# Zeroing the experts' regions in 34 fixed transfers along the recurrence, in place of 12 tails after the counts

### Which function is being tuned?

```python
# layer 0: GRU over 128 steps (batch 32, width 128), then a mixture of 12 experts
h      = gru(x, cond)                      # 4096 tokens
logits = (h @ Wr + br) / 1.5
top_val, top_idx = top_k(logits, 2)        # each token goes to 2 experts
x = x + shared_geglu(h) + sum_k softmax(top_val)[k] * expert[top_idx[k]](h)
# layer 1: tanh RNN over tokens' rows with the same state, then a quantized two-layer FFN
...
```

### What was edited?

SyncE zeroes rows j\*128 to j\*128+127 of all 12 regions in one transfer (1536 rows of 512 B, 786 KB), for j from 0 to 33, at most two in flight. The first 30 are issued behind the weight loads 2 to 31, the last 4 and the pad of 256 rows behind them. GpSimd's scatter of quad j waits until transfer j has landed. The transfers that depended on the counts, and VectorE's two instructions for them, are gone.

```diff
-        def zero_tails(eng, lo, hi):
-            tails = [eng.alloc_register(f"tail{e}") for e in range(lo, hi)]
-            eng.wait_ge(tail_ready, 1)
-            eng.load(tails, tail[0:1, lo:hi])
-            for e in range(lo, hi):
-                row = eng.snap(tails[e - lo], min_val=e * REGION, max_val=e * REGION + TOKENS)
-                eng.dma_start(slots_in[ds(row, T_ROWS), :].rearrange("(q a) n -> q a n", a=2), zeros[:, :, :])\
-                   .then_inc(zeroed, 16)
...
 # SyncE
+            def zero_rows(j):
+                if j >= 2:
+                    sp.wait_ge(zeroed[j % 2], 16 * (j // 2))
+                rows = slots_in[0:E * REGION, :].rearrange("(e r) n -> r e n", e=E)[j * P:(j + 1) * P]
+                sp.dma_start(rows, zeros[:, 0:1, :].to_broadcast([P, E, D])).then_inc(zeroed[j % 2], 16)
+
+            sp.wait_ge(consts, 7)
             for c in range(2, QUADS):
                 sp.wait_ge(w1_lo, c - 1)
                 load_weights(c)
-            sp.wait_ge(consts, 7)
+                zero_rows(c - 2)
+            for j in range(QUADS - 2, REGION // P):
+                zero_rows(j)
             sp.dma_start(slots_in[E * REGION:N_ROWS, :].rearrange("(q a) n -> q a n", a=2), zeros[:, :, :])\
-              .then_inc(zeroed, 16)
-            zero_tails(sp, 0, E // 2)
+              .then_inc(pad_zeroed, 16)
...
             sp.wait_ge(scattered, 16 * 2 * QUADS)
-            sp.wait_ge(zeroed, 16 * (E + 1))
+            for p in range(2):
+                sp.wait_ge(zeroed[p], 16 * (REGION // P // 2))
+            sp.wait_ge(pad_zeroed, 16)
...
 # GpSimd, send(j)
                 pool.wait_ge(h_tok_ready, j + 1)
+                pool.wait_ge(zeroed[j % 2], 16 * (j // 2 + 1))
...
 # ScalarE, after the last quad
-            act.wait_ge(consts, 7)
-            zero_tails(act, E // 2, E)
...
 # VectorE, once the counts are known
-            dve.tensor_tensor(tail_f[:, :], l_ps[0:1, count_at:count_at + E], region_at[0:1, :], ALU.add).then_inc(sl, 1)
...
-            dve.wait_ge(sl, 1)
-            dve.tensor_copy(tail[:, :], tail_f[:, :]).then_inc(tail_ready, 1)
```

More of the change, by code:

```diff
@@ L192, in build @@
         ends = sb("ends", [P, E])
-        tail_f = sb("tail_f", [1, E])
-        tail = sb("tail", [1, E], I32)
         spare = sb("spare", [1, E])
@@ L282, in build @@
         consts_c = sem("consts_c")
-        zeroed = sem("zeroed")
+        zeroed = [sem(f"zeroed{p}") for p in range(2)]
+        pad_zeroed = sem("pad_zeroed")
         hot_ready = sem("hot_ready")
@@ L288, in build @@
         picks = sem("picks")
-        tail_ready = sem("tail_ready")
         last_pick = sem("last_pick")
@@ L1395, in _ @@
                               ALU.mult).then_inc(last_pick, 1)
-            dve.wait_ge(sl, 2)
+            dve.wait_ge(sl, 1)
             dve.tensor_scalar(cnt[:, 1, :], cnt[:, 0, :], MAGIC, None, ALU.add).then_inc(sl, 1)
@@ L1399, in _ @@
             dve.tensor_reduce(sent_f[:, :, last:last + 1], pick_last[:, :, :], AX_X, ALU.add).then_inc(last_pick, 1)
-            dve.wait_ge(sl, 3)
+            dve.wait_ge(sl, 2)
             dve.tensor_scalar(cnt[:, 2, :], cnt[:, 1, :], MAGIC, None, ALU.subtract).then_inc(sl, 1)
@@ L1403, in _ @@
             dve.tensor_copy(sent[:, :, last:last + 1], sent_f[:, :, last:last + 1]).then_inc(sent_last, 1)
-            dve.wait_ge(sl, 4)
+            dve.wait_ge(sl, 3)
             dve.tensor_tensor_scan(ends[:, :], ones_e[:, :], cnt[:, 2, :], 0.0, ALU.mult, ALU.add).then_inc(sl, 1)
             dve.tensor_scalar(spare[:, :], cnt[0:1, 2, :], -float(T_ROWS), float(REGION), ALU.mult, ALU.add).then_inc(sl, 1)
-            dve.wait_ge(sl, 6)
+            dve.wait_ge(sl, 5)
             dve.tensor_tensor(past[:, :, :], ends[0:1, :].unsqueeze(1).to_broadcast([1, N_TABLE, E]),
                               iota_t[:, :].unsqueeze(2).to_broadcast([1, N_TABLE, E]), ALU.is_le).then_inc(sl, 1)
-            dve.wait_ge(sl, 7)
+            dve.wait_ge(sl, 6)
             dve.tensor_reduce(eid_f[:, :], past[:, :, :], AX_X, ALU.add).then_inc(sl, 1)
@@ L1414, in _ @@
                               spare[:, :].unsqueeze(1).to_broadcast([1, N_TABLE, E]), ALU.mult).then_inc(sl, 1)
-            dve.wait_ge(sl, 8)
+            dve.wait_ge(sl, 7)
             dve.tensor_scalar(eid_m[:, :], eid_f[:, :], float(E - 1), None, ALU.min).then_inc(sl, 1)
-            dve.wait_ge(sl, 10)
+            dve.wait_ge(sl, 9)
             dve.tensor_copy(eid[:, :], eid_m[:, :]).then_inc(eid_ready, 1)
@@ L1422, in _ @@
                .then_inc(tile_hot_ready, 1)
-            dve.wait_ge(sl, 11)
+            dve.wait_ge(sl, 10)
             dve.scalar_tensor_tensor(start_f[:, :], iota_t[:, :], float(T_ROWS), start_s[:, :], ALU.mult, ALU.add)\
                .then_inc(sl, 1)
+            dve.wait_ge(sl, 11)
+            dve.tensor_scalar(start_m[:, :], start_f[:, :], float(E * REGION), None, ALU.min).then_inc(sl, 1)
             dve.wait_ge(sl, 12)
-            dve.tensor_scalar(start_m[:, :], start_f[:, :], float(E * REGION), None, ALU.min).then_inc(sl, 1)
-            dve.wait_ge(sl, 13)
             dve.tensor_copy(start_row[:, :], start_m[:, :]).then_inc(start_ready, 1)
@@ L1436, in _ @@
                                   top_i[:, :, k:k + 1].to_broadcast([P, QUADS, E]), ALU.is_equal).then_inc(sl, 1)
-            dve.wait_ge(sl, 14)
+            dve.wait_ge(sl, 13)
             dve.scalar_tensor_tensor(shift[:, :], cnt[:, 3, :], float(T_ROWS), region_at[:, :], ALU.mult,
@@ L1455, in slot_rows @@
             def slot_rows():
-                dve.wait_ge(sl, 17)
+                dve.wait_ge(sl, 16)
                 for k in range(2):
@@ L1459, in slot_rows @@
                                       shift[:, :].unsqueeze(1).to_broadcast([P, QUADS, E]), ALU.mult).then_inc(sl, 1)
+                dve.wait_ge(sl, 18)
+                dve.tensor_reduce(shift_f[:, :, :], picked[:, :, :, :], AX_X, ALU.add).then_inc(sl, 1)
                 dve.wait_ge(sl, 19)
-                dve.tensor_reduce(shift_f[:, :, :], picked[:, :, :, :], AX_X, ALU.add).then_inc(sl, 1)
-                dve.wait_ge(sl, 20)
                 dve.wait_ge(picks, PICK_STEPS * (QUADS - 1))
                 dve.tensor_tensor(slot_f[:, :, :], shift_f[:, :, :], sent_f[:, :, :], ALU.add).then_inc(sl, 1)
-                dve.wait_ge(sl, 21)
+                dve.wait_ge(sl, 20)
                 dve.tensor_copy(slot[:, :, :], slot_f[:, :, :]).then_inc(slot_ready, 1)
```

### What did one profiled run look like?

How to read it: one execution, slowest core, us unless ns; L and a number is a source line. 1 busy time by engine, 2 the same in 40 slices (tenths; PEclk the granted TensorE clock), 3 DMA queues, 4 the chain that set the end, 5 groups by cost and what they waited for, 6 DMA issues and landing times.

```text
span 695.4 us, 19982 instructions
## 1 busy us (share of the span) xinstructions
PE 589.3 (85%) x5413; PEld 460.5 (66%) x5418; DVE 489.3 (70%) x2332; ACT 309.7 (45%) x1201; POOL 257.8 (37%) x579
## 2 busy tenths in 40 slices
PE   1799999999999999995899999999747888888853
PEld 1676666666666666664789898988736666676632
DVE  3678888888888888887655555555312789998886
ACT  0333333333333333332334343434212688888874
POOL 3035554444555544455000000000056666664221
PEclk9989999999999999996899999999955577868755
DMA  5911110001111001113122221212111111211001
GB/s 151 393 34 32 32 32 28 22 31 32 32 32 33 28 21 31 33 32 115 54 77 70 69 74 62 75 60 75 39 54 53 42 44 60 60 57 49 24 16 30
DMA packets 33908, 39.75 MB, mean 57 GB/s; under 512 B 6706, under 2 KB 30410, under 8 KB 33494
## 3 DMA queue, kind: packets, MB, share of 16 engines
q1 hardware_dynamic: 28912, 30.21, 13.5%
q0 software_dynamic: 4096, 8.40, 4.0%
q10 hardware_dynamic: 870, 0.79, 0.4%
HBM read 23.62 MB, written 13.63 MB: 54 GB/s over the span
## 4 chain that ended last, share of the span: by engine, by line
PE 54%; DVE 18%; issue 10%; ACT 6%; POOL 6%; DMA 2%; SPq 1%; DVEq 1%; ACTq 1%; POOLq 0%
PE bank L692 28%; PE bank L914 12%; POOL we_sb L625 4%; PE bank L704 3%; PE bank L680 2%; DVE s_act L1349 2%; ACT g_c L1054 2%; PE bank L983 2%; DVE g_e_p L1303 2%; DVE g_rh_p L1286 2%; DVE xt_sb L1633 2%; PE bank L885 1%; POOL rsq L649 1%; DVE xt_sb L1572 1%; DMA we_sb<-slots_out,slot 1%
## 5 line engine op out<-in xcount | busy, mean ns | idle before, releaser
L625 POOL DMA_INDIRECT we_sb<-slots_out,slot x64 | 66.3, 1036 | 202.5 <-DMA slots_out<-e_y 178.4
L692 PE MATMUL bank<-bias,ones_b 128*128 128x256 bf16 (+1 forms) x434 | 104.6, 249 | 0.0
L1506 DVE SCALAR_TENSOR_TENSOR e_act<-bank,be_col,e_gl 128x256 f32<-128x256 f32 x129 | 54.5, 477 | 54.2 <-ACT e_gl L1119 50.0
L914 PE MATMUL bank<-xg_t,we_sb 128*128 128x256 f16 x774 | 92.5, 274 | 0.0
L914 PEld LDWEIGHTS bank<-xg_t,we_sb 128*128 x774 | 76.2, 98 | 8.9
L606 POOL DMA_INDIRECT slots_in<-h_tok,sent x64 | 74.0, 1156 | 17.5 <-issue 17.0
L983 PEld LDWEIGHTS bank<-r_t,rwh_sb 128*128 128x128 f32 x254 | 58.5, 272 | 31.2 <-ACT r_t L1199 26.5
L983 PE MATMUL bank<-r_t,rwh_sb 128*128 128x32 f32 x254 | 61.9, 333 | 14.1 <-ACT r_t L1199 13.3
L1054 ACT ACTIVATE g_c<-bank 128x32 f32<-128x32 f32 x128 | 25.2, 197 | 101.1 <-PE bank L692 101.1
L572 POOL TENSOR_SCALAR hot_q<-iota_e,tix 128x12 f32<-128x12 f32 x62 | 20.1, 329 | 127.7 <-DVE tix L1342 127.7
L692 PEld LDWEIGHTS bank<-g_rh_p,w_prod 128*128 128x128 f16 x384 | 27.7, 98 | 58.9 <-DVE g_rh_p L1286 24.4
(11 more groups left out here) (225 smaller groups left out, 1438.1 us busy)
## 6 DMA issues: line engine op xcount, KB each, us to landing
xg<-slots_in SPq DMA_DIRECT2D x43, 128.0 KB, 2.0
slots_out<-e_y SPq DMA_DIRECT2D x43, 128.0 KB, 1.9
e_gl<-in_we SPq DMA_DIRECT2D x32, 144.0 KB, 2.2
we_sb<-in_we SPq DMA_DIRECT2D x1, 2304.0 KB
res<-in_x_tok SPq DMA_DIRECT2D x1, 2048.0 KB, 12.6
res<-x SPq DMA_DIRECT2D x16, 128.0 KB, 2.0
out<-o_sb SPq DMA_DIRECT2D x32, 64.0 KB, 1.7
xt_sb<-in_x_t SPq DMA_DIRECT2D x1, 1792.0 KB, 7.9
```

Of the source, the lines that this page charges most:

```text
L625: pool.indirect_dma_start(out=y_got[:, k, 2 * m + p, :], out_offset=None, in_=slots_out, in_offset=bass.IndirectOffsetOnAxis(ap=slot[:, k, ...
L692: return pe.matmul(dst, w, v, start=False, stop=False, skip_group_check=True)
L914: mm = pe.matmul(ps[:, n * T_ROWS:(n + 1) * T_ROWS], we1_p[:, ds(e * (2 * HR) + (at + w_part * W_LO), P)], xg_t[p][:, x_part, :], start=(n ...
L1506: dve.scalar_tensor_tensor(e_act[p][:, c, :], up_ps[p][n][:, at:at + T_ROWS], be1_col[:, c, ds(i, 1)], e_gl[p][:, c * T_ROWS:(c + 1) * T_R ...
```

### How fast was the old version?

| what | before |
|---|---|
| median of three executions | 699.23 us |
| profiled execution: its own time | 697.19 us |
| profiled execution: span of the trace | 695.4 us |
| busy share: PE, DVE, ACT, POOL | 85%, 70%, 45%, 37% |
| HBM read, written | 23.62 MB, 13.63 MB |
| longest wait of SyncE's queue for the counts (L418) | 22.5 us, once |

### What happened to the run time?

Change in run time: -0.43%.

| | before | after |
|---|---|---|
| median of seven executions | 699.23 us | 696.09 us |
| lowest and highest | 698.27, 700.32 | 694.96, 697.30 |
| ratio to before, 95% interval | | 0.9957 (0.9944 to 0.9970) |
| profiled execution: its own time, span | 697.19, 695.4 us | 695.52, 693.7 us |
| HBM written | 13.63 MB | 38.80 MB |

The kernel became 3.1 us faster, clear of noise. The profiled executions differ by 1.7 us only.

The account below looks back on a forecast made before the run. The handover bounds the gain: the first expert tile's load, freed from the zero wait, goes 1.9 us sooner at best, less 0.4 us for start rows; 699.2 - 1.5 = 697.7 us, 8 times in 10 between 696.2 and 700.3.

Parts of the forecast that it names:

- What ends the wait for the first expert tile: Handover from recurrence to experts: the load waits for the last scatter or start-row table, not the last zero transfer.
- How much it gives: Handover: first tile's load at about 327.4 in place of 329.35 us, 1.9 us less at best; kernel gain 1.5 us.
- the forecast's own terms: Handover: load 1.9 us sooner at best, of which SyncE's fetch of two start rows keeps 0.4 us.
- The last scatter's start: End of the recurrence: the last scatter starts at 324.60 us, as in the trace before the change.
- Its landing: Handover: the last scatter lands in the median 2.6 us, so its rows are in DRAM at 327.2 us.
- SyncE's reading of the first two tiles' start rows: Handover: SyncE fetches two start rows after 325.1 us, formerly hidden by the zero wait; estimated to keep 0.4 us.
- The cost of 26.7 MB more along the recurrence: Recurrence: 34 transfers, each 5.0 us by packets or 2.4 by bytes, within a 9.4 us quad; scatters have slack.
- The weight chunks: Recurrence: the 144 KB weight load lands some microseconds after its 2.2 us, but is wanted a quad later.
- The way to slower: After the last weight load: five zero transfers at 8 us, not 5, end near 337 us; kernel 707 us.

### Why was the prediction right in direction, and half the size?

The forecast was 697.7 us with a range of 696.2 to 700.3; the measured median of 696.09 us lies at the range's lower edge, 0.1 us under it. It forecast a gain of 1.5 us and the kernel gained 3.1.

**What ends the wait for the first expert tile: right.** The forecast said that the last zero transfer goes off the chain and the last scatter takes its place. It did. Time from the router's last indices to TensorE's first work on a tile fell from 12.47 to 9.77 us in the profiled executions. The main cause of the measured 3.1 us is this stretch; with the 12 late transfers put back on top of the change the kernel took 698.20 us, its time before the change measured beside it being 698.15 us.

**How much it gives: mis-sized, 1.5 us forecast, 2.7 us in the trace.** The forecast took away the wait for the zeroes, kept the last scatter's start from the trace of before and gave it the median landing of all 64 scatters, 2.6 us. The last scatter itself took longer in that trace (GpSimd's scatter line, the last one alone):

```profile
DMA to landing us min/median/max: 3.7/3.7/3.7
```

It landed at 328.3 us, only 0.8 us ahead of the last zero transfer at 329.13. So taking away the wait alone could give 0.8 us, and the larger part of the gain is that the scatter lands sooner once the zeroes are gone, which was no part of the forecast's reasoning. That its 2.6 us is nearer to the 2.23 us of the changed kernel than to the 3.73 us of its own trace is luck. Three terms make nearly all of the difference of 1.15 us (2.70 less the 1.55 that the forecast's own terms give):

- The last scatter's start was taken at 5.63 us after the indices; it is 5.28 us, since the second of GpSimd's last four scatters takes 0.96 us in place of 1.28, and the third 1.07 in place of 1.13. Why they are shorter is not shown; the last section has what speaks on it.
- Its landing was taken at 2.6 us; it is 2.23 us.
- SyncE's reading of the first two tiles' start rows was put at 0.4 us on top; it costs none, because the table `start_row` is written 1.7 us before the last scatter lands (326.08 and 327.77 us) and the reads fit in between. They are the next limit: with the 12 transfers shrunk to 16 KB each the load went out 1.61 us after the table was written, with nothing else to wait for. By that the load of the changed kernel could have gone at 327.69 us, an estimate, and it went at 327.95.

That the bytes and not the wait are the larger part is shown by the run in which the 12 transfers of 128 KB were issued but not waited for: 11.70 us for the stretch, against 12.17 us with the wait and 9.94 us with the same transfers at 16 KB. So of the 2.2 us between the last two numbers 0.5 us are the wait and 1.8 us come with the bytes: 1.5 us because the last scatter lands in 2.25 us in place of 3.72, the rest because it starts sooner. The DMA engines' rows of the kernel before show the state that causes it (stretch, length, busy us of PE, PEld, DVE, ACT, POOL, granted clock, DMA share, GB/s):

```profile
324.00:326.00 2.00, 1.57 (x9) 1.35 (x8) 1.93 (x9) 0.20 (x1) 1.25 (x2) 0.50 1.06 338
326.00:328.00 2.00, 1.44 (x7) 1.28 (x6) 1.46 (x6) 1.88 (x7) 0.00 (x0) 0.50 0.95 306
```

After the change:

```profile
324.00:326.00 2.00, 0.72 (x4) 0.53 (x5) 1.90 (x8) 1.08 (x4) 1.53 (x2) 0.50 0.20 66
326.00:328.00 2.00, 2.00 (x12) 2.00 (x11) 1.79 (x8) 0.23 (x1) 0.49 (x1) 0.50 0.11 33
```

Before, the mean busy share of the 16 DMA engines is about 1 just while the last scatter's rows are in flight. The Trainium skill, "DMA: Bandwidth & Descriptors", section "Issuing engines are not separate DMA queues", says that transfers started by different engines end up on the same 16 DMA engines and interleave, and that starting them from several saves only the time of issuing. The trace agrees: the 12 zero transfers came from SyncE and ScalarE, the scatter from GpSimd, and it landed in 3.73 us with their bytes beside it and in 2.23 us without.

**The cost of 26.7 MB more along the recurrence: right.** The forecast gave 5.0 us for a transfer, within a quad of steps of 9.4 us; it measured 4.5 us (median), and quads stayed at 9.36 us. What slowed down are the scatters, from a median landing of 2.6 us to 4.5, and as the forecast said, nothing waits for them before the end. With only the first 16 transfers, 14.2 MB less, the ratio to before was 0.9960 (0.9948 to 0.9973) against 0.9957: no difference. The weight chunks land in 2.3 us, not some microseconds late as forecast, since they are issued ahead of the zeroes of their quad.

**The way to slower: it had room.** The forecast feared that the last five large zero transfers, behind the last weight load, take 8 us each and end near 337 us. They crowd indeed, with the DMA share at 1.04 from 300 to 312 us and 5.8 to 7.1 us to the landing of each of the last four. But two are in flight at a time, so that one lands about every 3 us; the last transfer, the pad of 128 KB behind them, is issued at 309.6 us and lands at 316.1 us, 11.7 us before the last scatter.

**What the profiled pair hides.** It shows 1.7 us, not 3.1, as the changed kernel's recurrence ended 1.29 us later in it, by two quads of 10.0 us in which the granted clock fell below full speed (0.67 and 0.72 of it in stretches of 5 us). The kernel with only the first 16 zero transfers had such a quad too, at a DMA share of 0.00 to 0.09, 140 us after the last of them; a second profile of the changed kernel had one, at another place. They need no zero traffic; whether the traffic makes them more frequent is not settled. The stretch before the first tile, in contrast, measured 9.77 and 9.78 us in two traces of the changed kernel and 9.90 us with only the first 16 zero transfers. The remaining 0.4 us between its 2.7 us and the medians' 3.1 us is within the interval (2.1 to 3.9 us). The expert tiles took 0.36 us less in this pair, and TensorE's granted clock was back at full speed 3.1 us after its first work on a tile in place of 4.1; but a second trace of the changed kernel has 4.0 us there and 159.87 us for the experts, as before the change (159.83). So no cause of the 0.4 us is shown.

### What carries over to other kernels?

Work that depends on late information and only guards against leftovers can be done in full, without the information, where there is slack: 26.7 MB in the recurrence cost nothing measurable, 1.57 MB at the handover cost 2.7 us. When a transfer is taken off a critical wait, read the landing of the one that is next, itself and not a median, and do not price it at that old time either: look at the DMA share of the stretch. It was about 1 here, and with the bytes gone the next one's landing shrank from 3.73 to 2.23 us. Before a difference of a microsecond between two traces is explained, cut them at common events; here one stretch gained 2.7 us and clock dips elsewhere took 1.3 us back.

### What did the runs show of the hardware that was not expected?

- GpSimd's scatter instruction took from 0.95 to 1.53 us, and its length does not need bytes beside it: in the kernel before, one of the two scatters of a quad took about 1.37 us with the DMA share at 0.10. It goes with where VectorE's instructions lie. The third of the last four scatters, with the 12 transfers of 128 KB beside it (the kernel before, DMA share 0.89 while it ran) and the reduction `start_s` on VectorE:

```profile
323.16 1.13 POOL L606 DMA_INDIRECT slots_in<-h_tok,sent  x1 [0.30 <-issue]
...
323.69 0.73 DVE L1419 TENSOR_REDUCE start_s<-past_spare 1x48 f32<-1x576 f32 x1
```

  The same without them, in the changed kernel with only 16 zero transfers (DMA share 0.18):

```profile
323.41 1.13 POOL L606 DMA_INDIRECT slots_in<-h_tok,sent  x1 [0.30 <-issue]
...
323.94 0.73 DVE L1414 TENSOR_REDUCE start_s<-past_spare 1x48 f32<-1x576 f32 x1
```

  Both times `start_s` starts 0.53 us into the scatter, and the scatter takes 1.13 us. In the changed kernel it starts at 0.47 us and the scatter takes 1.07; with the 12 transfers at 16 KB it starts after the scatter, which takes 0.96. For the second scatter (1.28 us in the three kernels with 12 transfers of 128 KB, 0.96 to 0.98 in the others) bytes and VectorE's timing change together: VectorE's reduction `eid_f` starts 0.48 us into it in those three, 0.1 to 0.2 or 0.8 us in the others. No run tells the two apart. How VectorE would lengthen the scatter, no run shows.
- The granted clock fell in single quads of the recurrence, for 0.55 to 0.67 us of loss each, with PE busy for 4.56 to 4.94 us of each 5 us around it. In the changed kernel's trace it stood at 0.50, its lower level, from 245 to 247 us and at 1.00 from 238 to 244, with PE busy for 5.77 of those 6 us.
- SyncE's issue of the pad of 128 KB behind the last large zero transfers took 3.47 us, where the same issue took 0.42 us before the change: with two transfers of 1536 rows outstanding, the issuing queue itself was held up. It came free at 313.06 us, as the older of the two landed (313.18). That it was the landing that freed it is not shown.
